# First layer of the edge networks as two f32r products over a stacked right side, and a node stage that runs phase by phase

## The chip, the cores and the metric

The kernel runs on one core of one Trainium2 chip, in one launch. The time is what the device takes for one execution, in microseconds (us); a later comparison is made between runs of both kernels on the same chip. Before the change the median of three runs is 4953.81 us (4952.58 to 4956.01).

## The reference

Two graph layers follow each other over the same 200000 edges and 12500 nodes, with 64 features a node, 64 and 9 features an edge, and 8 heads of 16. The edges are sorted by `dst`. The inputs of the first layer carry index 0 = `src` (the neighbour) and index 1 = `dst` (the node that collects). Cut to what matters:

```python
def tensor_product(x_e, sh, w, C):           # out[e,o] = w[e,o] * sum_{d,s} x[e,d] sh[e,s] C[d,s,o]
    acc = sh[:, 0:1] * (x_e @ C[:, 0, :])
    for s in range(1, S):                    # S = 9
        acc = acc + sh[:, s:s + 1] * (x_e @ C[:, s, :])
    return acc * w
def mlp2(x, w1, b1, w2, b2):
    return jax.nn.relu(x @ w1 + b1) @ w2 + b2

# first layer: attention over the edges
q = (x @ Wq).reshape(n, H, DQK)
wk = mlp2(edge_features, k_w1, k_b1, k_w2, k_b2)       # edge_features: [200000, 64]
wv = mlp2(edge_features, v_w1, v_b1, v_w2, v_b2)
k = tensor_product(x[edge_dst], edge_sh, wk, Cqk)      # [E, 128]
v = tensor_product(x[edge_dst], edge_sh, wv, Cv)       # [E, 128]
attn = jnp.einsum('ehd,ehd->eh', q[edge_src], k)
alpha = softmax of attn over the edges with the same edge_src
upd = jax.ops.segment_sum(v * alpha[..., None], edge_src) @ W_out
out = x @ W_self + upd
out = (out - out.mean(0)) * rsqrt(out.var(0) + eps) * gamma + beta   # over all nodes
x = layernorm(x + out)                                 # over a node's 64 features

# second layer: mean of the edge features, then three layers
agg = scatter_mean(edge_features, receiver, n)
y = relu(concat([agg, x]) @ W0 + b0)
y = relu(y @ W1 + b1)
y = y @ W2 + b2
x = layernorm(x + y)
```

(In the call, `edge_index` is the stack of `src` and `dst`, and the first layer unpacks it as `edge_dst, edge_src = edge_index`: the rows that are gathered are those of `src`, and the sums go to the sorted `dst`.)

## The kernel before

**Data.** 200000 edges are cut into 392 chunks (`NC`) of 512 edges (`CH`), a chunk into four tiles of 128 (`TC`). Edge features lie in memory by feature (64 rows), so a chunk's features are a 64x512 block; two chunks are loaded at once, the even one on partitions 0 to 63 and the odd one on 64 to 127 of `e2` (L459). The hidden layer of both edge networks (64 columns for the keys, 64 for the values) is one fp32 product, `w1[:, c%2, :]` by `e2`, where `w1[:, 0]` has the weights on the upper 64 rows and zeros below, and `w1[:, 1]` the other way round (L812). PE has two ways for 32-bit numbers here: plain fp32, and the type f32r, for which the kernel splits a number in a first part (`hi`, as f32r keeps it) and the rest (`lo`), and adds products of the parts.

**The loop.** `steps()` runs step t = −1, 0, 1, ... on every engine; eight chunks stand in a loop body. Step t works on chunk c = t+1 (turning x, products with the harmonics, hidden layer), on chunk t (tensor products, keys, values, scores), on t−6 (`LAG`; weights of the softmax, `weigh`, the segment matrices) and t−7 (the sums over segments). Every fourth step closes a group of four chunks and works out its segment maxima. Each engine goes through its own written order and waits on semaphores:

- PE: `sums` first half (L860, two products of 200 columns), `turned_x` (L802, four transposes of gathered x into `xbank`), `hidden` (L812), `sums` second half, `tensor_products` (L830, L832, L833: 56 f32r products of 256 columns), after odd chunks four transposes of `e2` (L818), `edge_weights` (L842 to L845: 16 products of 256 columns), and once or twice a group a transpose for the maxima.
- DVE: `products` (L688, two instructions of 1536 and 1024 columns, `z` = x times harmonics), `weigh` (L696), `query_weights` (L703, waits for the gathered queries), `hidden_rest` (L709), `z_rest` (the pair of L713, 1536 and 512 columns, and L722, 64x512), `keys_and_values` (L731, L734), `scores` (L741), the maxima (L751, L753) and L762, L763.
- ACT: `sums` (L611), `edge_weights` (L574), `weights` (L567), `hidden` (L588), `sums`, `maxima` (L617), `z_first_part` (L582), `hidden_first_part` (L603), `z_first_part`, `segments` (L627 four times, L632), `feature_rows` (L597).
- POOL: for each chunk eight gathers by indirect DMA, 128 rows each, four of x (L532, `gx`) and four of the queries (L537, `gq`), three chunks ahead (slots for four). Before a chunk's gathers it waits until PE has turned the x of the chunk that had the slot (`x_full`) and DVE has used its queries (`wkq_done`, the end of L703). In every fourth step it copies the next indices (L513) and in one of four it makes a look-up (L552).
- SP: stores a chunk's rows (L485), loads the harmonics (L448, L449; each row broadcast over 64 partitions, 1.15 MB a chunk), the features (L459), the targets (L466) and masks (L473).

The product of a step on PE needs what DVE made in the same step (`zlo`, L713 and L722); `keys_and_values` of step t comes behind the tensor products of step t.

**After the loop** the rows of the chunks are mended where a segment runs over a chunk's end, then gathered by node and turned (`o0`, the first layer's output, and `eh`, the mean of the edge features times its half of W0; 64 features in 128 rows, two halves of the nodes beside each other, 6400 columns). The last block (`fin2`, L1294 to L1392) is the node stage: mean and variance of `o0` over all nodes (L1363 reduces 6250 columns on DVE, L1321 squares them on ACT, `fold` adds the two halves on PE); from these a gain `st[:,7]` and a bias `st[:,9]`; then two turns of 8 blocks (`GN`) of 400 columns. A turn is a row of phases, each over its 8 blocks and 8 PSUM banks: `r` = x + bias (ACT, L1340), `y` = gain·o0 + r (DVE, L1381), `mean` (PE, a product with `mn`, which averages over features), `dd` = y − mean (DVE), `sq` (ACT), `var` (PE), `lg` = ln(var + eps) (ACT, L1346), `rs` = exp(−lg/2) (L1347), `x1` = dd·rs (DVE, L1385), `z0` (PE), `s0` = z0 + eh (DVE), `h0` = relu (ACT), `z1` (PE), `h1` = relu (ACT), `z2` (PE), `y2` = z2 + b2 + x1 (DVE), `mean2`, `dd2`, `sq2`, `var2`, `lg2`, `rs2` (L1351, L1352), `o` = dd2·rs2 (DVE, L1392), and SP stores `o`. All products of the stage are L1299, told apart by their operands; two buffers serve several phases (`y_` is also h1, `r_` also y2).

## Time and profile before

| | |
|---|---|
| median of three runs | 4953.81 us (4952.58 to 4956.01) |
| the profiled execution | 4955.06 us |
| its span (first to last instruction) | 4953.1 us |
| mean granted clock of PE | 0.973 |
| busy PE, DVE, POOL, ACT | 4700.8, 4062.8, 3598.5, 3281.4 us (95, 82, 73, 66%) |
| the loop's body | about 87 us to 4523 us |
| DMA | 1003 MB, 203 GB/s over the span |
| the gathers of x, of queries (L532, L537) | 1568 each, mean 1.080 and 1.016 us, 0.30 us of issue before each |
| the hidden layer's product (L812) | 392 times, two passes each |

A busy engine is one whose instructions of work overlap the time; the time in which it only decodes, waits or issues a DMA is not counted. Since matmuls are pipelined and their ends are modelled, the mean of 598 ns for a pass of L812 is longer than the distance between two starts, so prices of PE's instructions are read from distances between starts. [...] The busy share of an engine in the whole span mixes the loop with the stages before and behind it, which hold some 90 and 430 us.

### The profile page before, as it was taken

To read this page: it belongs to the slowest core of one execution; us is meant where nothing else is said; L and a number is where in the kernel's file an instruction comes from. 1 tells how busy PE (TensorE), PEld (TensorE's weight loads), DVE (VectorE), ACT (ScalarE), POOL (GpSimd) and SP (SyncE) were. 2 spreads that over 40 slices of the span, in tenths; PEclk is the share of its full clock that TensorE was granted. 3 is DMA by queue.
4 is the path that set the end of the run, shared out by engine and by line. 5 is a ranking of instruction groups with operands and counts; after the bars stand their busy time and mean duration, and the time that the engine had idled before them with its cause. 6 is when DMAs were issued, how large, how long until landed. Compare 5 with 4: busy or idle time off the path is not lost. (4 is left out here: it accounts for less than half of the span.)

```text
span 4953.1 us, 115236 instructions
## 1 busy us (share of the span) xinstructions
PE 4700.8 (95%) x35582; PEld 4437.3 (90%) x35582; DVE 4062.8 (82%) x5044; ACT 3281.4 (66%) x6495; POOL 3598.5 (73%) x3494
## 2 busy tenths in 40 slices
PE   6999999999999999999999999999999999998256
PEld 6899999999999999999999999999999999997243
DVE  4888888888888888888888888888888888886435
ACT  2566667777666666676776666666767766666127
POOL 3777777777777777777777777777777777773460
PEclk9999999999999999999999999999999999998578
DMA  8899999999999999999999999999999999996320
GB/s 220 184 220 219 217 216 217 217 217 215 218 216 217 215 218 217 215 218 216 218 214 219 216 215 217 217 217 215 218 216 217 214 219 217 215 217 147 92 63 27
DMA packets 679343, 1003.23 MB, mean 203 GB/s; under 512 B 105939, under 2 KB 364053, under 8 KB 679045
## 3 DMA queue, kind: packets, MB, share of 16 engines
q1 hardware_dynamic: 560740, 750.71, 69.1%
q0 software_dynamic: 112960, 242.16, 21.0%
q10 hardware_dynamic: 5600, 9.83, 0.7%
q8 instruction: 22, 0.36, 0.0%
q14 instruction: 21, 0.16, 0.0%
HBM read 823.43 MB, written 178.93 MB: 202 GB/s over the span
## 5 line engine op out<-in xcount | busy, mean ns | idle before, releaser
L830 PE MATMUL psum<-chi,zhi 128*128 128x256 f32 x7840 | 2193.1, 287 | 0.0
L833 PE MATMUL psum<-clo,zhi 128*128 128x256 f32 x7840 | 2116.8, 279 | 0.0
L532 POOL DMA_INDIRECT gx<-in_xg,idxs x1568 | 1693.8, 1080 | 474.7 <-issue 473.3
L537 POOL DMA_INDIRECT gq<-qtab,idxs x1568 | 1592.5, 1016 | 477.9 <-issue 477.6
L832 PE MATMUL psum<-chi,zlo 128*128 128x256 f32 x6272 | 1749.8, 279 | 0.0
L688 DVE TENSOR_TENSOR z<-psum,shb 128x1536 f32<-128x1536 f32 (+1 forms) x784 | 1132.5, 1486 | 428.6 <-PE psum L802 428.6
L830 PEld LDWEIGHTS psum<-chi,zhi 128*128 128x128 f32 x7840 | 1473.8, 188 | 2.0 <-issue 2.0
L833 PEld LDWEIGHTS psum<-clo,zhi 128*128 128x128 f32 x7840 | 1473.2, 188 | 0.0
L832 PEld LDWEIGHTS psum<-chi,zlo 128*128 128x128 f32 x6272 | 1179.5, 188 | 1.9 <-issue 1.9
L611 ACT ACTIVATE ot<-psum 128x400 f32<-128x400 f32 x784 | 399.3, 509 | 941.5 <-PE psum L860 940.1
L582 ACT ACTIVATE zhi<-z 128x1536 fp32r<-128x1536 f32 (+1 forms) x784 | 1007.5, 1285 | 1.6 <-DVE z L688 1.5
L713 DVE TENSOR_TENSOR zlo<-z,zhi 128x1536 fp32r<-128x1536 f32 (+1 forms) x784 | 930.6, 1225 | 0.0
L860 PEld LDWEIGHTS psum<-rv,seg 128*128 128x128 f32 x3136 | 539.5, 192 | 210.4 <-issue 110.6
L860 PE MATMUL psum<-rv,seg 128*128 128x200 f32 x3136 | 669.9, 337 | 20.0 <-ACT seg L632 15.2
L627 ACT ACTIVATE far<-drow,ndcol 128x128 f32<-128x128 bf16 x1568 | 499.5, 402 | 0.0
L842 PE MATMUL psum<-b2hl,ones 128*128 128x256 f32 x1568 | 455.8, 291 | 3.5 <-DVE hidlo L709 3.5
L844 PE MATMUL psum<-w2hi,hidlo 128*128 128x256 f32 x1568 | 441.3, 281 | 0.0
L843 PE MATMUL psum<-w2hi,hidhi 128*128 128x256 f32 x1568 | 440.8, 281 | 0.0
L845 PE MATMUL psum<-w2lo,hidhi 128*128 128x256 f32 x1568 | 440.6, 281 | 0.0
L574 ACT ACTIVATE ww<-psum 128x1024 f32<-128x1024 f32 x392 | 399.6, 1019 | 21.7 <-PE psum L845 21.7
L812 PE MATMUL psum<-e,w 128*128 128x512 f32 x784 | 404.3, 598 | 0.0
L597 ACT ACTIVATE rv<-psum 128x512 f32<-128x512 f32 x196 | 117.7, 600 | 341.1 <-PE psum L818 341.1
(210 smaller groups left out, 6273.5 us busy)
## 6 DMA issues: line engine op xcount, KB each, us to landing
shb<-in_shT SPq DMA_DIRECT2D x392, 640.0 KB
shb<-in_shT SPq DMA_DIRECT2D x392, 512.0 KB
rows<-ot SPq DMA_DIRECT2D x392, 416.0 KB
e<-in_eT SPq DMA_DIRECT2D x392, 128.0 KB
drow<-rankd SPq DMA_DIRECT2D x392, 128.0 KB
gx<-in_xg,idxs POOLq DMA_INDIRECT x1568
gq<-qtab,idxs POOLq DMA_INDIRECT x1568
qtab<-qs ACTq DMA_DIRECT2D x25, 256.0 KB, 6.0
```

The costliest lines, as they stand in the source:

```text
L532: nc.gpsimd.indirect_dma_start(out=gx[:, s, k, :], out_offset=None, in_=xg[:, :], in_offset=bass.IndirectOffsetOnAxis(ap=ids[:, k:k + 1], ...
L537: nc.gpsimd.indirect_dma_start(out=gq[:, s, k, :], out_offset=None, in_=qtab[:, :], in_offset=bass.IndirectOffsetOnAxis(ap=ids[:, TC + k:T ...
L582: f(zhi[:, s, j, :], z[:, j, :], ACT.Copy).then_inc(zhi_done, 1)
L627: f(far[:, k * P:(k + 1) * P], drow[:, s, k * P:(k + 1) * P], ACT.Abs, bias=ndcol[:, bass.ds(b.value() * TC + k, 1)]).then_inc(far_done, 1)
L688: v.tensor_tensor(z[:, j, :], xbank.unsqueeze(1).broadcast_to([P, n, CH]), shb[:, s, j, :], ALU.mult).then_inc(z_done, 1)
L713: rest = lambda j: v.tensor_tensor(zlo[:, s, j, :], z[:, j, :], zhi[:, s, j, :].bitcast(fp32), ALU.subtract).then_inc(zlo_done, 1)
L830: mm(tpb[:, k, :], zhi[:, s, j, e], chi[:, j, :], start=(j == 0), stop=False)
L832: mm(tpb[:, k, :], zlo[:, s, j, e], chi[:, j, :], start=False, stop=False)
L833: last = mm(tpb[:, k, :], zhi[:, s, j, e], clo[:, j, :], start=False, stop=(j == ST - 1))
L842: mm(wb[:, k, :], ones[:, :], b2hl[:, :], start=True, stop=False)
L844: mm(wb[:, k, :], hidlo[:, e], w2hi[:, :], start=False, stop=False)
L860: last = mm(gbank[:, 256 * k:256 * k + O + D + H], seg[:, s, t * P:(t + 1) * P], rv[:, b.slot(UN), t, :], start=True, stop=True)
```

## The change

**The loop.** The features are split in two parts as the other operands already are. `es` [128, 2, 512] is new: for chunk j of a pair, ACT copies the features' first part to the rows on which they lie (`features_first_part`, two 64x512 copies for each pair of chunks), and DVE writes the rest, features minus first part, to the other 64 rows (`features_rest`, two 64x512 subtractions). So a chunk's features stand on all 128 rows, first part on one half and rest on the other. The weights are repeated on both halves and split as well (`w1hi`, `w1lo`, both [128, 128] in f32r), and `hidden` on PE is two f32r products of 512 columns in place of one fp32 product. PE waits for `eslo_done` (the subtraction) in place of the load; SP's next load of `e2` waits for `eslo_done` in place of `h_full`. ACT makes its two copies in the step before an even chunk's hidden layer, ahead of `segments`; DVE makes its two in the same step, behind `z_rest` and ahead of `keys_and_values`. `es` and `w1hi`, `w1lo` take the place of `w1`; a second group of buffers is opened where the old `edges` group ended.

**The node stage.** The 16 blocks (`NN`) run in one go, each phase over all 16 with the 8 banks used twice; where PE writes a bank it waits for the reader of what stood there (`READS`). `y` is written by DVE straight into `xp` (gain·o0 + x; `r` is gone), and the mean is taken off in the product itself: `cmat` = identity − `mn`, so that `cy` = cmat·y gives the centred value, to which DVE adds the centred bias `cbias[:,0]`. In the second normalisation `cm2` = M2 times cmat (made once, by a transpose, a product and two ACT copies) gives z2 centred, and `mean2` is gone. `h1` moves from ACT to DVE. `cbias` is copied from its bank by DVE behind the 16 `y` instructions, and PE's `cy` waits for that copy (`st_d` 7). The sum over `o0` is collected by ACT's copies in the stage before (`accum_out` into `osum`), and DVE reduces 16 columns in place of 6250.

The order of DVE in the loop, in the step of an odd chunk c (the next one begins an even chunk's hidden layer), before:

```order
L709 TENSOR_TENSOR hidlo<-hid,hidhi 128x512
L713 TENSOR_TENSOR zlo<-z,zhi 128x1536
L713 TENSOR_TENSOR zlo<-z,zhi 128x512
L722 TENSOR_TENSOR zhi<-z,zhi 64x512
L731 TENSOR_TENSOR kq<-psum,ww 128x512
L734 TENSOR_TENSOR rv<-psum,ww 128x4x128
L741 TENSOR_REDUCE attn<-kq 128x32
```

and with the change (all lines are some 25 to 33 further down):

```order
L734 TENSOR_TENSOR hidlo<-hid,hidhi 128x512
L746 TENSOR_TENSOR zlo<-z,zhi 128x1536
L746 TENSOR_TENSOR zlo<-z,zhi 128x512
L755 TENSOR_TENSOR zhi<-z,zhi 64x512
L741 TENSOR_TENSOR es<-e,es 64x512 x2
L764 TENSOR_TENSOR kq<-psum,ww 128x512
L767 TENSOR_TENSOR rv<-psum,ww 128x4x128
L774 TENSOR_REDUCE attn<-kq 128x32
```

Two subtractions (`e` is `e2`) stand between the rest of `z` and the keys, in every second step; nothing else on DVE moved in the loop.

The order of PE in the node stage before, one turn of 8 blocks, which is run twice:

```order
L1294 MATMUL psum<-st,fold 128x2 x2
L1299 MATMUL psum<-y_,mn 128x400 x8
L1299 MATMUL psum<-sq_,mn 128x400 x8
L1299 MATMUL psum<-x_,m0x 128x400 x8
L1299 MATMUL psum<-dd_,m 128x400 x8
L1299 MATMUL psum<-y_,m 128x400 x8
L1299 MATMUL psum<-r_,mn 128x400 x8
L1299 MATMUL psum<-sq_,mn 128x400 x8
```

and with the change, once:

```order
L1331 MATMUL psum<-idn,m 128x128
L1333 MATMUL psum<-st,fold 128x2
L1336 MATMUL psum<-cmat,m2t 128x128
L1338 MATMUL psum<-st,fold 128x2
L1342 MATMUL psum<-bcol,cmat 128x2
L1354 MATMUL psum<-xp,cmat 128x400 x16
L1354 MATMUL psum<-sq_,mn 128x400 x16
L1354 MATMUL psum<-x_,m0x 128x400 x16
L1354 MATMUL psum<-sq_,m 128x400 x16
L1354 MATMUL psum<-dd_,cm 128x400 x16
L1354 MATMUL psum<-sq_,mn 128x400 x16
```

Seven products of 8 blocks, twice, have become six of 16 blocks; the three small products that prepare `cm2` and `cbias` are new. The diff, cut to its core:

```diff
-        w1 = eb("w1", [P, 2, P])
+        w1hi = eb("w1hi", [P, P], f32r)
+        w1lo = eb("w1lo", [P, P], f32r)
...
+                    v.tensor_copy(w1hi[:, :], w1[:, :]).then_inc(w_split, 1)
+                    dve.wait_ge(w_split, 7)
+                    v.tensor_tensor(w1lo[:, :], w1[:, :], w1hi[:, :].bitcast(fp32), ALU.subtract)
...
+            es = ms("es", [P, 2, CH], f32r)
...
-                            sp.wait_ge(h_full, c.value() - 2)
+                            sp.wait_ge(eslo_done, c.value() - 2)
...
+                    def features_first_part(c):
+
+                        act.wait_ge(e_in[c.r // 2 % 2], 32 * (c.turn(4) + 1))
+                        if c.old(2):
+                            act.wait_ge(h_full, c.value())
+                        for j, d in ((0, slice(0, D)), (1, slice(D, P))):
+                            f(es[d, j, :], e2[d, c.r // 2 % 2, :], ACT.Copy).then_inc(eshi_done, 1)
...
                             z_first_part(c, 1)
+                        if (c + 1).there() and c.r % 2 == 1:
+                            features_first_part(c + 1)
                         if b.there():
                             segments(b)
...
+                    def features_rest(c):
+                        dve.wait_ge(eshi_done, c.value() + 2)
+                        if c.old(2):
+                            dve.wait_ge(h_full, c.value())
+                        for j, d, other in ((0, slice(0, D), slice(D, P)), (1, slice(D, P), slice(0, D))):
+                            v.tensor_tensor(es[other, j, :], e2[d, c.r // 2 % 2, :], es[d, j, :].bitcast(fp32),
+                                            ALU.subtract).then_inc(eslo_done, 1)
...
                             z_rest(c)
+                        if (c + 1).there() and c.r % 2 == 1:
+                            features_rest(c + 1)
                         if t.there():
...
                     def hidden(c):
-                        s = c.r // 2 % 2
-                        pe.wait_ge(e_in[s], 32 * (c.turn(4) + 1))
+                        pe.wait_ge(eslo_done, c.value() + 1)
                         if c.old(1):
                             pe.wait_ge(hid_done, c.value())
                         if c.old(2):
                             pe.wait_ge(et_done, c.turn(2))
-                        mm(hbank, w1[:, c.r % 2, :], e2[:, s, :], start=True, stop=True).then_inc(h_full, 1)
+                        mm(hbank, w1hi[:, :], es[:, c.r % 2, :], start=True, stop=False)
+                        mm(hbank, w1lo[:, :], es[:, c.r % 2, :], start=False, stop=True).then_inc(h_full, 1)
 
...
-            MADE = {"pe": ("mean", "var", "z0", "z1", "z2", "mean2", "var2"),
-                    "act": ("r", "sq", "lg", "rs", "h0", "h1", "sq2", "lg2", "rs2"),
-                    "dve": ("y", "dd", "x1", "s0", "y2", "dd2", "o")}
+            MADE = {"pe": ("cy", "var", "z0", "z1", "z2", "var2"),
+                    "act": ("sq", "lg", "rs", "h0", "sq2", "lg2", "rs2"),
+                    "dve": ("y", "dd", "x1", "s0", "h1", "dd2", "o")}
...
-                                f(o0[:, cols(i, j)], banks[j][:, 0:W1C], ACT.Copy).then_inc(o0_copied, 1)
+                                f(o0[:, cols(i, j)], banks[j][:, 0:W1C], ACT.Copy,
+                                  accum_out=osum[:, bass.ds(i * G + j, 1)]).then_inc(o0_copied, 1)
...
+                READS = {"cy": "dd", "var": "lg", "z0": "s0", "z1": "h1", "z2": "dd2", "var2": "lg2"}
...
+                        t.transpose(banks[7][:, 0:P], m2[:, :], idn[:, :]).then_inc(centred_made, 1)
+                        pe.wait_ge(st_d, 1)
+                        t.matmul(banks[0][:, 0:2], fold[:, :], st[:, 0:2], start=True, stop=True).then_inc(st_pe, 1)
+                        pe.wait_ge(centred_made, 2)
+                        pe.wait_ge(centre_made, 1)
+                        t.matmul(banks[6][:, 0:P], m2t[:, :], cmat[:, :], start=True, stop=True).then_inc(centred_made, 1)
+                        pe.wait_ge(st_d, 3)
+                        t.matmul(banks[1][:, 0:2], fold[:, :], st[:, 2:4], start=True, stop=True).then_inc(st_pe, 1)
+
+                        pe.wait_ge(centre_made, 2)
+                        pe.wait_ge(centre_made, 3)
+                        t.matmul(banks[5][:, 0:2], cmat[:, :], bcol[:, :], start=True, stop=True).then_inc(st_pe, 1)
+
+                        before = None
+
+                        def product(name, lhsT, after, src):
+                            nonlocal before
+                            for j in range(NN):
+                                wait_made(pe, after, j)
+                                if j >= 8:
+                                    wait_made(pe, READS[name], j - 8)
+                                elif before:
+                                    wait_made(pe, READS[before], j + 8)
+                                t.matmul(bank_of(j), lhsT[:, :], src(j), start=True, stop=True).then_inc(made_by["pe"], 1)
+                            before = name
+
+                        of = lambda k: lambda j: W(k, j)
+                        pe.wait_ge(centred_made, 4)
+                        pe.wait_ge(st_d, 7)
+                        product("cy", cmat, "y", lambda j: xp[:, ncols(j)])
+                        product("var", mn, "sq", of("sq"))
+                        product("z0", m0x, "x1", of("x1"))
+                        product("z1", m1, "h0", of("sq"))
+                        product("z2", cm2, "h1", of("dd"))
+                        product("var2", mn, "sq2", of("sq"))
...
+                        each_block("dd", lambda j: f(W("sq", j), W("dd", j), ACT.Square))
+                        each_block("var", lambda j: f(W("sq", j), bank_of(j), ACT.Ln, bias=epsc[:, 0:1]))
+                        each_block("lg", lambda j: f(W("sq", j), W("sq", j), ACT.Exp, scale=-0.5))
+                        each_block("s0", lambda j: f(W("sq", j), W("dd", j), ACT.Relu))
+                        each_block("dd2", lambda j: f(W("sq", j), W("x1", j), ACT.Square))
+                        each_block("var2", lambda j: f(W("sq", j), bank_of(j), ACT.Ln, bias=epsc[:, 0:1]))
+                        each_block("lg2", lambda j: f(W("sq", j), W("sq", j), ACT.Exp, scale=-0.5))
...
+                        v.tensor_tensor(cmat[:, :], idn[:, :], mn[:, :], ALU.subtract).then_inc(centre_made, 1)
+                        v.tensor_copy(bcol[:, 1:2], mb[:, 2:3]).then_inc(centre_made, 1)
...
-                        ov = o0[:, :].rearrange("d (t p) -> d t p", p=P)[:, :, 0:ROWS_OK]
-                        v.tensor_reduce(st[:, 0:1], ov, AX.XY, ALU.add).then_inc(st_d, 1)
+                        v.tensor_reduce(st[:, 0:1], osum[:, :], AX.X, ALU.add).then_inc(st_d, 1)
...
+                        v.tensor_tensor(bcol[:, 0:1], st[:, 8:9], gb[:, 1:2], ALU.add).then_inc(centre_made, 1)
...
+                        each_block(None, lambda j: v.scalar_tensor_tensor(
+                            out=xp[:, ncols(j)], in0=o0[:, ncols(j)], scalar=st[:, 7:8], in1=xp[:, ncols(j)],
+                            op0=ALU.mult, op1=ALU.add))
+                        dve.wait_ge(st_pe, 3)
+                        v.tensor_copy(cbias[:, :], banks[5][:, 0:2]).then_inc(st_d, 2)
+                        dve.wait_ge(st_d, 7)
+                        each_block("cy", lambda j: v.tensor_scalar(W("dd", j), bank_of(j), cbias[:, 0:1], None, ALU.add))
+                        each_block("rs", lambda j: v.tensor_tensor(W("x1", j), W("dd", j), W("sq", j), ALU.mult))
+                        each_block("z0", lambda j: v.tensor_tensor(W("dd", j), bank_of(j), eh[:, ncols(j)], ALU.add))
+                        each_block("z1", lambda j: v.tensor_scalar(W("dd", j), bank_of(j), mb[:, 1:2], 0.0, ALU.add, ALU.max))
+
+                        each_block("z2", lambda j: v.scalar_tensor_tensor(
+                            out=W("x1", j), in0=bank_of(j), scalar=cbias[:, 1:2], in1=W("x1", j), op0=ALU.add, op1=ALU.add))
+                        each_block("rs2", lambda j: v.tensor_tensor(W("sq", j), W("x1", j), W("sq", j), ALU.mult))
```

## Rows read from the trace of the kernel before

**Rows 1.** Windows: us, busy (count) of PE, PEld, DVE, ACT, POOL; clock; DMA; GB/s.

```profile
1200.00:2200.00 1000.00, 1000.00 (x7798) 955.58 (x7797) 871.48 (x1059) 698.96 (x1388) 777.77 (x750) 1.00 0.98 216
```

**Rows 2.** Waits, 1000 to 4000 us: total, times, longest.

```profile
ACT ot L611 <- PE psum L860: 633.3, 264, 3.6
POOL gq L537 <- issue: 321.8, 1056, 0.3
...
DVE z L688 <- PE psum L802: 276.1, 264, 1.9
```

**Rows 3.** Windows of L802 alone, the second half of the loop.

```profile
2002.00:4522.50 2520.50, 133.27 (x888) 111.22 (x889) 1.00 0.98 216
```

**Rows 4.** POOL's timeline, 100 to 112: start, length, instruction, idle before.

```profile
104.32 2.41 POOL L537 DMA_INDIRECT gq<-qtab,idxs  x1 [0.31 <-issue]
...
110.85 0.94 POOL L532 DMA_INDIRECT gx<-in_xg,idxs  x1 [0.30 <-issue]
```

**Rows 5.** POOL's timeline, 212 to 240 us.

```profile
214.83 1.36 POOL L532 DMA_INDIRECT gx<-in_xg,idxs  x1 [0.31 <-issue]
...
226.68 1.35 POOL L532 DMA_INDIRECT gx<-in_xg,idxs  x1 [0.30 <-issue]
228.33 1.01 POOL L532 DMA_INDIRECT gx<-in_xg,idxs  x1 [0.30 <-issue]
...
237.58 1.35 POOL L532 DMA_INDIRECT gx<-in_xg,idxs  x1 [0.30 <-issue]
```

**Rows 6.** DVE's timeline of the same stretch.

```profile
213.62 2.35 DVE L713 TENSOR_TENSOR zlo<-z,zhi 128x1536 fp32r<-128x1536 f32 x2
...
225.42 2.39 DVE L713 TENSOR_TENSOR zlo<-z,zhi 128x1536 fp32r<-128x1536 f32 x2
227.84 0.68 DVE L722 TENSOR_TENSOR zhi<-z,zhi 64x512 fp32r<-64x512 f32 x1
...
236.33 2.40 DVE L713 TENSOR_TENSOR zlo<-z,zhi 128x1536 fp32r<-128x1536 f32 x2
```

**Rows 7.** DVE's timeline, 104 to 112 us.

```profile
104.16 2.35 DVE L713 TENSOR_TENSOR zlo<-z,zhi 128x1536 fp32r<-128x1536 f32 x2
```

**Rows 8.** Windows of L532 alone: 28 chunks and 7 chunks.

```profile
180.53:488.98 308.45, 114.58 (x112) 0.99 0.97 215
87.41:168.98 81.57, 29.61 (x28) 0.98 0.82 172
```

**Rows 9.** PE's timeline, 121 to 124.2 us.

```profile
123.58 0.90 PE L802 MATMUL psum<-idn,gx 128*128 128x128 f32 x3 [3.94 <-DMA gx<-in_xg,idxs]
```

**Rows 10.** PE's timeline, 2000.7 to 2004.2 us.

```profile
2001.18 0.28 PE L844 MATMUL psum<-w2hi,hidlo 128*128 128x256 f32 x1
2001.30 0.28 PE L845 MATMUL psum<-w2lo,hidhi 128*128 128x256 f32 x1
...
2002.52 1.02 PE L812 MATMUL psum<-e,w 128*128 128x512 f32 x2
2003.38 0.84 PE L860 MATMUL psum<-rv,seg 128*128 128x200 f32 x4
```

**Rows 11.** ACT by line and shape, 1200 to 2200 us: busy, mean ns, idle.

```profile
L603 ACT ACTIVATE hidhi<-hid 128x512 fp32r<-128x512 f32 x89 | 56.8, 638 | 0.0
```

**Rows 12.** DVE's timeline, node stage.

```profile
4821.75 6.66 DVE L1363 TENSOR_REDUCE st<-o 128x1 f32<-128x6250 f32 x1
...
4946.30 3.97 DVE L1392 TENSOR_TENSOR sq_<-dd_,rs_ 128x400 f32<-128x400 f32 x8 [7.75 <-ACT rs_ L1352]
```

**Rows 13.** PE's timeline, node stage, first turn.

```profile
4841.63 8.61 PE L1299 MATMUL psum<-y_,mn 128*128 128x400 f32 x16 [4.22 <-DVE y_ L1381]
4850.08 5.54 PE L1299 MATMUL psum<-sq_,mn 128*128 128x400 f32 x16
```

**Rows 14.** ACT's timeline, node stage, first turn.

```profile
4858.03 3.52 ACT L1347 ACTIVATE rs_<-lg_ 128x400 f32<-128x400 f32 x8
```

**Rows 15.** Windows, whole core, behind the long wait of PE.

```profile
124.00:128.00 4.00, 4.00 (x19) 2.97 (x18) 3.27 (x3) 1.56 (x2) 3.09 (x4) 0.62 0.23 63
```

More of the change, by code:

```diff
@@ L158, in gnn_kernel, with eb @@
         ndcol = eb("ndcol", [P, EC])
+        edges = ctx.enter_context(ExitStack())
+        def eb(name, shape, dt=fp32):
+            return edges.enter_context(nc.sbuf_tensor(name, shape, dt))
         load = sem("load")
@@ L168, in gnn_kernel @@
             ctp = ps("ctp", [P, ST, KV])
+            w1 = ps("w1", [P, P])
             w2 = ps("w2", [P, KV])
@@ L670, in _ @@
                     act.wait_ge(lastd_in, 16)
+                    features_first_part(Chunk(0, 0))
                     steps(act, step)
@@ L890, in _ @@
                     steps(pe, step)
+        edges.close()
         edges.close()
@@ L1278, in _ @@
                     def _(sp):
-                        def turn(i):
-                            for j in range(GN):
-                                wait_made(sp, "o", i, j)
-                                sp.dma_start(out[:, ncols(i, j)], W("sq", j)).then_inc(y_s[j], 16)
-                        turns_of(sp, NN // GN, turn)
+                        for j in range(NN):
+                            wait_made(sp, "o", j)
+                            sp.dma_start(out[:, ncols(j)], W("sq", j)).then_inc(y_s[j % GN], 16)
                         for j in range(GN):
@@ L1290, in _ @@
                         t = nc.tensor
-                        for k in range(2):
-                            pe.wait_ge(st_d, 1 + 2 * k)
-                            t.matmul(banks[k][:, 0:2], fold[:, :], st[:, 2 * k:2 * k + 2], start=True, stop=True).then_inc(st_pe, 1)
-                        def product(name, lhsT, after, src, i):
-                            for j in range(GN):
-                                wait_made(pe, after, i, j)
-                                t.matmul(bank_of(j), lhsT[:, :], W(src, j), start=True, stop=True).then_inc(made_by["pe"], 1)
```

87 lines of the change are left out of this document (26 added, 61 removed).

## The prediction

> **What bounds the kernel now.** I read the slices of the page first: from the second to the 36th all engines show the same digits, so nine tenths of the span are one loop over 392 chunks of 512 edges. Then the view by stages: in 1000 us of that loop PE is busy for all 1000, DVE for 871, ACT for 699, POOL for 778, at full granted clock [rows 1]. A busy PE alone says little, so the waits come next: in the middle 3000 us no row has PE waiting for anybody, while ACT and DVE wait for PE once a chunk, 2.4 and 1.05 us, and POOL's one entry is 0.3 us of issue ahead of each instruction [rows 2]. 222 chunks take 2520.5 us, 11.353 each (four transposes a chunk, 888 of them), and the stretch ends where the last chunk's begin, at 4522.5 [rows 3]. So PE sets the loop. But 750 POOL instructions with 0.3 us in front are 225 us beside the 778 busy: POOL has no gap either. That is what the reader must not pass over.
>
> Why POOL is full needs its order of time. A gather takes 0.94 us and 0.30 of issue, 1.25 in all [rows 4]. Eight a chunk are 10.0 us; one look-up (L552, the same price) in four chunks adds 0.31 and one index copy in four 0.1, together 10.4. The rest is holding: the gathers at 214.83 and 226.68 took 1.36 and 1.35 us, and each ended 0.22 us after the pair of L713 on DVE in whose time it began (213.62 + 2.35, 225.42 + 2.39) [rows 5, 6]. So did the one at 104.32, which took 2.41 us because it began at the pair's start, 104.16 [rows 4, 7]. L713 has two inputs in SBUF. Each chunk has one such pair, and with a gather every 1.25 us one of them always begins in it. The cheapest hold costs 0.42 us and 0.07 on the next gather, 0.49; the dearest 1.47 + 0.07. POOL therefore needs between 10.9 and 11.95 us a chunk, by where its gathers fall against DVE. It has been seen at two places: 28 chunks (112 gathers of x) in 308.45 us, 11.02, when nothing stopped it and it gained on PE; and 7 chunks in 81.57 us, 11.65, near the start [rows 8]. In that stretch PE had to wait for gathered rows, 3.94 us at 123.58 [rows 9].
>
> **The change in the loop.** *PE.* The fp32 product of L812 goes (two passes, from 2002.52 to 2003.38: 0.86 us) and two f32r products of 512 columns come. The trace has f32r products of 256 columns alone, 0.12 us apart [rows 10]; twice the columns is 0.24 each at most, less where a part of the 0.12 is overhead: 0.43 to 0.47 for both, I take 0.45. Should f32r of 512 columns cost what fp32 does, nothing is gained; that end stays in the range. PE's chunk falls by 0.41 to 10.94 us, 157 us over the 382 chunks that follow the start.
> *DVE.* Every second chunk gets two 64x512 subtractions from SBUF to SBUF of the kind of L722, 0.68 us and 0.61 when they follow each other: 0.61 a chunk on 9.89 (0.871 x 11.353) makes 10.50, under 10.94. Of the 1.05 us that DVE waits for PE, 0.61 and 0.41 go: it is just not late. In the steps where a subtraction meets the segment maxima it has 0.8 us too much and gives it back in the next, and PE wants its results (`kq`, `rv`) only after the transposes, products and sums at the head of the next step. I cost it at nothing; if that cover is too thin, a few tenths of a us a chunk, up to 40 us.
> *ACT.* Two copies of 64x512 in every second chunk at the price of L603, 0.64 us [rows 11]: 7.9 + 0.6 = 8.5 us, and 1.3 us in one step is inside the 2.4 it waits.
> *SP.* The wait in `features` moves from `h_full` to `eslo_done`, both long past when the wait for `et_full` behind it ends; nothing moves. The bytes stay. Their share is 0.98 [rows 1]; at 10.94 us it would be 1.02, and I can't exclude that landings get late then.
> *POOL.* Nothing is added or taken. But PE now asks for a chunk every 10.94 us and POOL gives one in 10.9 at the very best.
>
> **How fast POOL gives.** Between two L713 pairs POOL does a whole number of instructions, since the one that meets the pair is let go at its end. In the DVE step of 11.80 us (213.62 to 225.42) it did nine, 11.85 us; in that of 10.91 (to 236.33) eight and the copy, 10.90 us [rows 5, 6]. That is 34 in four chunks where 33 are needed: it gains on PE. With 0.41 less the steps are 11.39 and 10.50. Nine cost 9 x 1.25 + 0.49 = 11.74, more than either. So eight a step, 32 where 33 are needed; four chunks take 33/8 = 4.125 steps: 4.125 x 10.94 / 4 = 11.28 us a chunk. The lead that POOL has is used up within some tens of chunks, and from there PE waits for rows. Chunk 10's gathers start at 180.53, where the 308.45 us of [rows 8] begin. The last chunk's transposes then start at 180.53 + 381 x 11.28 + the lead that a chunk's rows need; that was 12.7 us at 123.58 (its first gather began at 110.85, [rows 4, 9]), and I take 13: 4491, 31 us earlier than 4522.5.
>
> The added subtractions have two inputs in SBUF as well. The gather behind a held one begins at 228.33 inside L722 (227.84, 0.68 long), and takes 1.01 us [rows 5, 6]: the nearest row to the new case puts the added hold at 0 to 0.07, which I take. The far end is their whole 0.61 us a chunk, in the last but one rival. [...]
>
> **The node stage.** The sum over `o0` is collected by the copies (0.2 us each, beside gathers that pace that stage), so the reduction of 6.66 us at 4821.75 falls to 0.2 [rows 12]; small DVE instructions, a product and two ACT copies ahead of the squares take 1 us of it back: -5.4.
> From the last statistic (4840.26) to the end of the last `o`, 4946.30 + 3.97 = 4950.27 [rows 12], it is 110.0 us, two turns of seven products. PE does 8 blocks in 5.4 us at the upper clock, and in 8.61 at a turn's start, where it comes from rest [rows 13]: 16 blocks are 10.75, from rest 13.9. After: 16 `y` 9.2 (PE must not start before `cbias` has been read, behind all of them; this eats what the dropped `r` gives); `cy` 13.9; `var` 10.75; last logarithm, table, first exponential and `x1` 3.05; `z0`, again from rest, 13.7; `z1`, `z2`, `var2` 32.25; last logarithm and table 1.9, 16 exponentials 7.1 (3.52 for 8, [rows 14]), last `o` 0.6. Sum 93, so -17. The bounds are all from rest or none: +13, -6. The stage and the statistics together -23 (-29 to -10).
>
> **Sum.** The profiled execution took 4955.06 us, 1.25 above the median of 4953.81. 4955 - 31 - 23 = 4901.
>
> **Rivals.**
> *PE stays the bound.* The holds fall at their cheapest, 10.9 < 10.94: -157 - 23 = 4775. For it: 11.02 was seen over 28 chunks. Against it: the count above. 0.16.
> *POOL at 11.02 again:* 180.53 + 381 x 11.02 + 13 = 4392, so -130 - 23 = 4802. For it: PE's waits stretch some steps to 11.8, in which nine fit. (Transfers at a share of 1.0 would be 11.13, between this and the forecast.) 0.20.
> *The holds get dearer: slower than before.* Once POOL is the last, DVE runs at a fixed distance behind it, as in the stretch of 11.65 us, and the pair can meet a gather at its dear end each time; or the subtractions cost POOL their whole 0.61 a chunk, 11.02 + 0.61 = 11.63. 180.53 + 381 x 11.65 + 13 = 4632, +110 - 23 = 5042. PE's waits also lower its clock, to 0.62 over the 4 us behind the long one [rows 15], but PE has time to spare there. It decides from 11.42 us a chunk on, where 193.5 + 381 x 11.42 - 23 is today's 4522.5. For it: the start is the one place where PE was faster than POOL. Against it: `weigh` (L696) was not yet in the loop there, so the holds came at another phase. 0.25.
> *The change doesn't do what it says* (f32r at 512 columns no faster): 4932. 0.04.
>
> **Numbers.** Forecast, POOL as the bound at 11.15 to 11.39 us a chunk, 4850 to 4945: 0.35. The rest as above. The range 4778 to 5010 leaves out half of the first rival and the far part of the slower one. A measurement of this kernel can tell 0.2%, 10 us, from no change: faster by more than that 0.70 (forecast nearly whole, both fast rivals, a part of the failed one), within it 0.06, slower 0.24.
>
> **What would show it.** L847 and L848 together 0.43 to 0.47 us. In the loop a new wait of PE, the transposes for `gx`, some 0.3 us a chunk; POOL still without a gap; 32 to 33 POOL instructions between four L746 pairs. If PE shows no wait, the first rival holds. Above 11.42 us a chunk, look whether the held gathers take 1.36 or 2.4 us. I am wrong altogether if PE waits for DVE or ACT.

## The result: 3.8% slower, and the profile after

The changed kernel takes 5141.73 us (median of 4, 5138.4 to 5145.76), the kernel before 4953.69 us: a ratio of 1.038, with a 95% interval of 1.0364 to 1.0395. The forecast was 4901 us, with a range of 4778 to 5010. The profiled execution spans 5138.3 us, 185.2 more than before.

The loop first. These are the windows views of the changed kernel: 1200 to 2200 us of the whole core (columns as in [rows 1]), and then L838 alone, PE's transposes of x (L802 before), over 360 chunks (PE, PEld, clock, DMA share, GB/s).

```profile
1200.00:2200.00 1000.00, 951.08 (x7432) 935.21 (x7430) 880.32 (x1093) 722.97 (x1406) 758.42 (x713) 0.97 0.92 207
```
```profile
301.90:4604.10 4302.20, 216.02 (x1440) 180.12 (x1440) 0.96 0.91 206
```

PE is no longer always busy (951 against 1000 in [rows 1]), nor is any other engine. 4302.2 / 360 = 11.951 us a chunk against 11.353 [rows 3]: 215 us more in these chunks, while the stages behind the loop are 25 us shorter (405.5 us from the start of the last chunk's transposes to the end, 430.6 before). The waits in the middle 3000 us name a guest that [rows 2] do not have:

```profile
ACT ot L633 <- PE psum L896: 590.7, 252, 4.6
...
ACT ot L633 <- issue: 196.3, 31, 8.3
PEld psum L896 <- ACT ot L633: 161.6, 31, 7.2
PE psum L896 <- ACT ot L633: 148.1, 31, 6.7
DVE z L713 <- PE psum L838: 123.2, 186, 1.2
...
POOL gx L546 <- DVE ww L728: 95.2, 31, 3.3
DVE rv L721 <- ACT rv L581: 93.9, 31, 5.0
```

31 times in 3000 us is once in 8 chunks, once a turn of the loop. ACT stands still ahead of its first instruction of the turn (L633, L611 before) with "issue" as the cause, that is, with nothing of the program that it waits for; PE and DVE then wait for ACT, and POOL for DVE. PE waits for nobody else in this stretch. ACT's timeline at the turn with the longest of these gaps (start, length, instruction, idle before), and PE's beside it:

```profile
2021.83 0.66 ACT L682 ACTIVATE signs<-grow,nodeh 128x448 bf16<-128x448 int32 x1
2022.39 0.19 ACT L682 ACTIVATION_READ_ACCUMULATOR signs<-grow,nodeh  x1
2030.86 0.51 ACT L633 ACTIVATE ot<-psum 128x400 f32<-128x400 f32 x1 [8.28 <-issue]
```
```profile
2031.41 1.70 PE L896 MATMUL psum<-rv,seg 128*128 128x200 f32 x4 [6.72 <-ACT ot L633]
```

Between these two instructions of ACT lies the branch back to the loop's head. What is done in that time stands in the table of DMA queues (packets, MB, share of 16 engines' span), of the changed kernel in 1000 to 4000 us:

```profile
q1 hardware_dynamic: 350939, 471.77, 70.3%
q0 software_dynamic: 68250, 146.03, 21.1%
q14 instruction: 156, 1.28, 0.2%
```

156 packets of 8192 B in 31 turns are five a turn. The kernel before has no q14 row in this stretch, and 21 packets in its whole page, 251 the changed one. The records of single packets in the trace place them: in 45 of 45 turns exactly one packet starts in ACT's gap, 4.1 us behind the branch (median). It takes 0.48 us, and ACT goes on 1.35 us after it has landed. This looks as if ACT fetched its program anew in every turn, which experiments 1 and 2 test. What passes in the 4.1 us ahead of the packet no run shows. The trace's records of ACT count 303 instructions from one branch to the next before and 317 after (14 more, from the two copies in each of four pairs of chunks and their waits), and ACT's loop begins 20 instructions later. The time behind the branch until ACT's next instruction, one of its sequencer's included, is 0.21 us before and 5.9 us (median) after.

The other parts, in the changed kernel. PE's hidden layer, DVE's added pair, and the node stage's products, each from its engine's timeline:

```profile
2001.59 0.60 PE L838 MATMUL psum<-idn,gx 128*128 128x128 f32 x4
2001.94 0.48 PE L847 MATMUL psum<-es,w1hi 128*128 128x512 f32 x1
2002.26 0.40 PE L848 MATMUL psum<-es,w1lo 128*128 128x512 f32 x1
2002.50 0.84 PE L896 MATMUL psum<-rv,seg 128*128 128x200 f32 x4
```
```profile
2020.80 1.40 DVE L741 TENSOR_TENSOR es<-e,es 64x512 fp32r<-64x512 f32 x2
```
```profile
5052.03 12.75 PE L1354 MATMUL psum<-xp,cmat 128*128 128x400 f32 x32 [8.20 <-DVE cbias L1430]
5064.62 10.91 PE L1354 MATMUL psum<-sq_,mn 128*128 128x400 f32 x32
```

The two f32r products take 0.56 us (2001.94 to 2002.50) where the fp32 one took 0.86 [rows 10]: 0.24 for the second, but 0.32 for the first, which follows the transposes. It also begins sooner behind their start, 0.35 us (2001.59 to 2001.94) where the fp32 product began 0.43 behind (to 2002.52, [rows 10]) in the kernel before:

```profile
2002.09 0.60 PE L802 MATMUL psum<-idn,gx 128*128 128x128 f32 x4
```

So from the transposes to the sums PE needs 0.91 us in place of 1.29, 0.38 less.

### The profile page after: what moved, and what is told of

The parts are those of the page before. It is cut to its first block and busy times, and to the rows that moved or that the text cites. A ratio compares the mean times of both kernels' runs of the same rounds, so it can differ in the third digit from the quotient of the medians.

```text
span 5138.3 us, 116471 instructions
## 1 busy us (share of the span) xinstructions
PE 4673.0 (91%) x35555; PEld 4543.1 (88%) x35555; DVE 4289.5 (83%) x5440; ACT 3528.5 (69%) x6878; POOL 3688.8 (72%) x3494
## 5 line engine op out<-in xcount | busy, mean ns | idle before, releaser
L866 PE MATMUL psum<-chi,zhi 128*128 128x256 f32 x7840 | 2241.4, 292 | 0.6 <-DVE rv L767 0.6
L869 PE MATMUL psum<-clo,zhi 128*128 128x256 f32 x7840 | 2159.5, 284 | 0.0
L551 POOL DMA_INDIRECT gq<-qtab,idxs x1568 | 1686.6, 1076 | 477.8 <-issue 477.5
L868 PE MATMUL psum<-chi,zlo 128*128 128x256 f32 x6272 | 1783.9, 284 | 0.0
L866 PEld LDWEIGHTS psum<-chi,zhi 128*128 128x128 f32 x7840 | 1516.4, 193 | 1.7 <-issue 1.3
L869 PEld LDWEIGHTS psum<-clo,zhi 128*128 128x128 f32 x7840 | 1510.7, 193 | 0.0
L633 ACT ACTIVATE ot<-psum 128x400 f32<-128x400 f32 x784 | 399.4, 509 | 1209.2 <-PE psum L896 915.0
L868 PEld LDWEIGHTS psum<-chi,zlo 128*128 128x128 f32 x6272 | 1213.5, 193 | 0.3
L896 PE MATMUL psum<-rv,seg 128*128 128x200 f32 x3136 | 708.4, 351 | 242.0 <-ACT ot L633 226.8
L721 DVE TENSOR_TENSOR rv<-rv 128x512 f32<-128x512 f32 x392 | 268.2, 684 | 169.2 <-ACT rv L581 169.2
L764 DVE TENSOR_TENSOR kq<-psum,ww 128x512 f32<-128x512 f32 x392 | 271.1, 692 | 108.3 <-PE psum L869 97.4
```

Source lines behind the costliest of these rows:

```text
L551: nc.gpsimd.indirect_dma_start(out=gq[:, s, k, :], out_offset=None, in_=qtab[:, :], in_offset=bass.IndirectOffsetOnAxis(ap=ids[:, TC + k:T ...
L866: mm(tpb[:, k, :], zhi[:, s, j, e], chi[:, j, :], start=(j == 0), stop=False)
L868: mm(tpb[:, k, :], zlo[:, s, j, e], chi[:, j, :], start=False, stop=False)
L869: last = mm(tpb[:, k, :], zhi[:, s, j, e], clo[:, j, :], start=False, stop=(j == ST - 1))
L896: last = mm(gbank[:, 256 * k:256 * k + O + D + H], seg[:, s, t * P:(t + 1) * P], rv[:, b.slot(UN), t, :], start=True, stop=True)
```

## The experiments

Two theories stood against each other for the stall. *Place:* ACT keeps only some pieces of its program, a guess that no trace shows directly; whether a loop body fits depends on where it begins. *Length:* 317 instructions are too many anywhere. A third is that the stall isn't instruction loading at all, but comes from the transfers or from POOL.

**1. The changed kernel with its loop moved** (`after_pad60`).

```diff
+                    for _ in range(60):
+                        act.sem_inc(act_passed, 1)
                     act.wait_ge(lastd_in, 16)
```

> The changed kernel, with 60 semaphore increments put on ACT ahead of the loop and nothing else. Theory 1 (place of the loop's code): in the changed kernel ACT stands still for 5.6 to 7.9 us behind the branch of every turn of the loop (8 chunks), while two pieces of 8192 B come over the instruction queue, five in each turn; before there were none. The loop of ACT has become 317 instructions instead of 303 and begins 20 later, and now reaches into one piece more than the engine keeps. 60 instructions of shift move its beginning over a piece's edge, and the body fits again: no gap behind the branch, no packets on the instruction queue during the loop, and the time is what the rest of the change makes of it: 4901 us if POOL's rate sets the loop (11.28 us a chunk), about 4775 to 4800 us if PE still does (10.94 to 11.02). Theory 2 (length alone): 317 instructions are too many at any place; the time stays 5140 us. Theory 3 (the stall isn't instruction loading, but DMA traffic or POOL's holds): 5140 us as well, and the packets stay or go without the gap following them.

Measured: 4959.42 us (4941.3 to 4964.73), ratio 1.0015 (1.0006 to 1.0024). 60 instructions that compute nothing take 182 us off (5141.73 to 4959.42). The table of queues has no q14 row from 1000 to 4000 us (22 packets in all), ACT's "issue" row is gone, and PE has a new one:

```profile
ACT ot L633 <- PE psum L898: 604.5, 276, 4.0
...
DVE z L715 <- PE psum L840: 198.4, 201, 5.4
PEld psum L840 <- issue: 75.0, 40, 4.6
PE psum L840 <- DMA gx<-in_xg,idxs: 63.2, 30, 4.3
```
```profile
306.30:4400.80 4094.50, 225.24 (x1440) 179.19 (x1440) 0.99 0.97 216
```

The length theory is refuted, and the third with it: nothing that the loop computes or transfers was touched, and packets and gap went together. The pace is 4094.5 / 360 = 11.374 us a chunk, and PE waits for gathered rows: the wait that the prediction named. The expected 4901 us for this case was missed by 58. The profiled execution is the fastest of this kernel, 4941.3 us, 18 under the median, so the pace of a usual execution may be up to 18 / 392 = 0.05 us a chunk longer than this.

**2. The kernel before with its loop moved** (`before_pad34`): the same edit with 34, its loop untouched.

> The kernel before, with 34 semaphore increments put on ACT ahead of the loop, so that its loop (still 303 instructions) ends where that of the changed kernel ends. Theory 1: the body now reaches into one piece more, ACT stands still for 5.5 to 8 us behind each of 48 branches, PE waits some 4 us of it and runs at the lower clock behind it: 5100 to 5230 us, though nothing in the loop is changed. Theory 2 (length alone) and theory 3: 4954 us, as before.

Measured: 5236.99 us, ratio 1.0576 (1.056 to 1.0593), a little over the expected. Its waits and queues:

```profile
ACT ot L611 <- issue: 176.0, 30, 6.9
```
```profile
q14 instruction: 152, 1.25, 0.1%
```

So nothing of the change is needed for the stall; 34 instructions ahead of the loop are enough. Here too one packet starts in each of 45 gaps, and ACT goes on 1.36 us after it has landed. 5.7% is more than the changed kernel lost. The pace is 4367.6 / 360 = 12.132 us a chunk, 6.2 us a turn over the 11.353 of before, and 47 turns of that make 293 us, near the 285 that the time rose by. The changed kernel had a wait for rows that the stall could cover; the kernel before, in which PE waits for no gather in this stretch, had none.

**3. The size of the pieces** (`before_pad162`): the same with 162, which is 128 more. If a shift by 128 brings the body to a like place, the stall is back, about 5240 us with five packets a turn; if not, the kernel stays at 4953 us without them.

> The kernel before, with 162 semaphore increments on ACT ahead of the loop, 128 more than in the kernel with 34 that took 5237 us. [...]

Measured: 5234.08 us, ratio 1.0568 (1.0546 to 1.0589), and again five packets a turn:

```profile
q14 instruction: 153, 1.25, 0.2%
```

A shift of 128 instructions repeats the loss to 3 us, and the packets lie at the same places: the five of a turn start 1, 10, 28, 161 and 279 instructions behind the branch at 34 and at 162 (medians of 46 turns, counted in the trace's records of ACT; the second is 10.5 at 34), in the changed kernel, whose loop begins 14 less far on than at 34, 1, 10, 46, 175 and 300. The last three are 125.5 instructions apart in the mean at 34 and 162, and 127 in the changed kernel. From these distances and the shift, 128 instructions to a packet of 8192 B are an estimate. All five places fit one rule, which is worked out from them and not measured directly: edges every 128 instructions, no packets where the body touches three of the pieces between them, and packets where it touches four. It fits if the loop of before begins 48 to 81 instructions into a piece; then 303 instructions from there touch three pieces and 34 or 162 further on four, and 317 touch four 20 further on and three 80 further on. Longer shifts and other sizes weren't run, and how much of its program ACT keeps no run shows.

**4. The node stage alone** (`node_alone`): the hunks from the statistics on, the loop of before.

> The kernel before with the new node stage and the sum collected by the copies, its loop untouched. By the prediction's working the stage and the statistics give 23 us (10 to 29): 4931 us. Rival: the waits on the bank's readers and on the bias eat the gain: 4945 to 4955 us. The loop's pace must stay at 11.353 us a chunk, with no packets on the instruction queue.

Measured: 4933.3 us against 4952.29, ratio 0.9964 (0.9951 to 0.9978), with the loop's pace at 4087.2 / 360 = 11.353. The time is 19 us less, and the stages behind the loop gave more than that: from the start of the last chunk's transposes to the end they take 405.9 us in place of 430.6, 24.7 less. The last chunk's transposes start 3.7 us later than before, at 4526.2. In the last chunks POOL's look-up came late, ACT waited for its rows and PE for ACT:

```profile
4512.14 0.67 ACT L658 ACTIVATE signs<-grow,nodeh 128x448 bf16<-128x448 int32 x1 [7.04 <-DMA grow<-in_dnow,rslot]
```
```profile
4514.55 1.70 PE L860 MATMUL psum<-rv,seg 128*128 128x200 f32 x4 [6.10 <-ACT ot L611]
```

The kernel before has no such wait there. Why POOL comes later in a loop that wasn't changed is open.

**5 to 7. What sets the loop without the stall.** All three start from the kernel of experiment 1, and each leaves out a part of the computation: the look-up of the right rows, the rest of the features, the rest of `z`.

Look-up off POOL (`no_lookup`):

```diff
-                            nc.gpsimd.indirect_dma_start(
-                                out=grow[:, :], out_offset=None, in_=dnow.rearrange("(r c) -> r c", c=SR),
-                                in_offset=bass.IndirectOffsetOnAxis(ap=rslot[:, 0:1], axis=0)).then_inc(row_in, 16)
...
+                            sp.wait_ge(row_slot, fetch + 1)
...
+                            sp.dma_start(grow[:, :], dnow.rearrange("(r c) -> r c", c=SR)[0:P, :]).then_inc(row_in, 16)
```

> The changed kernel with the 60 increments (4959 us, 11.374 us a chunk), in which POOL no longer makes the look-up (one indirect DMA of 1.25 us in four chunks, 0.31 us a chunk); SP loads fixed rows of the same size in its place, so the bytes stay and the look-up is left out of the computation. Theory A (POOL's rate sets the loop): 11.37 - 0.31 = 11.06 us a chunk, just above PE's own 11.02: 4825 to 4850 us. Theory B (the transfers set it, at a share of 0.97): same bytes, 4950 to 4965 us.

Subtractions cut (`no_rest`):

```diff
-                            v.tensor_tensor(es[other, j, :], e2[d, c.r // 2 % 2, :], es[d, j, :].bitcast(fp32),
+                            w = CH if isinstance(c.i, int) else 1
+                            v.tensor_tensor(es[other, j, 0:w], e2[d, c.r // 2 % 2, 0:w], es[d, j, 0:w].bitcast(fp32),
```

> The changed kernel with the 60 increments, in which the two subtractions of features_rest are cut to one column each inside the loop (the rest of the features is left out of the computation). Theory A as the prediction has it (between two L746 pairs POOL does a whole number of instructions, the subtractions hold it 0 to 0.07 us): 4940 to 4960 us, hardly less than 4959. Theory A2 (the added subtractions hold POOL for a good part of their 0.61 us a chunk): 11.37 - 0.2 to 0.35, 4825 to 4880 us. Theory B: 4950 to 4965 us.

One input in SBUF (`one_input`):

```diff
-                        rest = lambda j: v.tensor_tensor(zlo[:, s, j, :], z[:, j, :], zhi[:, s, j, :].bitcast(fp32),
-                                                         ALU.subtract).then_inc(zlo_done, 1)
+                        rest = lambda j: v.tensor_scalar(zlo[:, s, j, :], z[:, j, :], 0.001, None,
+                                                         ALU.mult).then_inc(zlo_done, 1)
```

> The changed kernel with the 60 increments, in which the pair of z_rest (L746 on DVE) scales z instead of subtracting its first part: one input in SBUF in place of two, same outputs in shape and place (the rest of z is left out of the computation). Theory A: the pair no longer holds POOL (0.49 us or more a chunk), POOL needs some 10.9 us or less and PE's own 11.02 us is the bound: 4820 to 4830 us, and no gather of over 1.3 us begins in the pair. Theory B: 4950 to 4965 us. If DVE were the bound in truth, its time would fall here as well: then POOL's gathers would still show holds of 1.36 us.

Measured: 4798.6 us (ratio 0.9686, 0.9669 to 0.9702), 4932.31 us (0.9963, 0.9949 to 0.9977) and 4803.8 us (0.9699, 0.9683 to 0.9716). The transposes of 360 chunks, in this order of kernels:

```profile
304.70:4273.70 3969.00, 216.04 (x1440) 180.14 (x1440) 1.00 0.99 223
```
```profile
302.10:4393.50 4091.40, 225.12 (x1440) 180.99 (x1441) 0.99 0.99 216
```
```profile
298.40:4267.40 3969.00, 216.04 (x1440) 180.12 (x1441) 1.00 0.98 223
```

Two quite different reliefs of POOL, one instruction in 33 or a shorter hold, lead to the same 11.025 us a chunk, in which PE waits for no gather, while the DMA engines move more per second than ever (share 0.99, 223 GB/s). So POOL's rate set the loop at 11.37, PE's own is 11.025, and the transfers set neither. Both times lie under the lowest expected ones, by 26 and 16 us. Those had been counted from 4959 us, the median of experiment 1, while the pace of 11.374 belongs to its profiled execution, 18 us faster. The subtractions leave the pace at 11.365 in the profile. By the medians they cost more, 27 us (4959.42 to 4932.31), under the expected 4940 to 4960. Spread over 392 chunks that is 0.07 us a chunk, just the upper end of what the prediction allowed. The profiled executions are 12.6 us apart (4941.3 and 4928.68): 3 in the 360 chunks, 4 ahead of them and 7 in the last 11, less 1.5 behind the loop. So the subtractions cost at most 0.07 us a chunk, and these runs don't say how much less.

**8. Half of the look-ups behind the loop** (`late`), a kernel that computes everything: POOL fetches 47 of them in the mend stage.

```diff
...
+            find = (m, None if first else i) if k % GC == 0 else None
+            step(Chunk(i, R0 + k), find, m if first and k == 1 else None, (m, i) if first and k == 3 else None)
...
+                    for k in range(TURNS):
+                        if k >= RING:
+                            pool.wait_ge(late_counted, k - RING + 1)
+                        nc.gpsimd.indirect_dma_start(
+                            out=lgrow[:, k % RING, :], out_offset=None, in_=dnow.rearrange("(r c) -> r c", c=SR),
+                            in_offset=bass.IndirectOffsetOnAxis(ap=rlate[:, k:k + 1], axis=0)).then_inc(late_in[k % RING], 16)
                     pool.wait_ge(r1_in, 16 * BT)
```

> A version that computes everything: the changed kernel with the 60 increments, in which every second look-up (47 of 98) leaves the loop. ACT still finds its row in the loop (into a column of its own), POOL fetches the rows behind the loop, in the mend stage, where it otherwise waits 37 us for DVE, and ACT counts there. If POOL's rate sets the loop, POOL has 8.125 instructions a chunk instead of 8.25. By the rule of whole instructions between two L746 pairs (8 in a step) a chunk takes 8.125 / 8 steps of 11.02 us, 11.19: -70 us in the loop; by mean prices (8.125 x 1.363 us = 11.07) it takes 11.07 to 11.1, or PE's own 11.02: -105 to -135 us. Behind the loop 47 look-ups are 59 us in a gap of 37: +22 us, a little more for ACT's counts. Together 4959 - 70 + 22 = 4911 by the rule, 4850 to 4875 by mean prices. Theory B (transfers): 4980.

Measured: 4944.29 us (ratio 0.9984, 0.9975 to 0.9993). The pace fell to 4056.5 / 360 = 11.268, far from the 11.07 of mean prices and nearer to the 11.19 of whole instructions: 38 us. Behind the loop it cost 43 us (447.2 from the last chunk's transposes to the end, 403.7 in experiment 1) and not 22. A part of this is time in which DVE's long instructions hold POOL's fetches there as well: of the 47, 11 took 1.40 to 3.80 us, and each of these ended 0.74 to 0.83 us behind the DVE instruction of 1.8 to 3.4 us in which it began. All 47 took 59.1 us, 15 more than at 0.94 each. In the same stage of the next kernel (`late_bias`), a scan on DVE and the fetch that begins in it:

```profile
4602.48 3.42 DVE L1095 TENSOR_TENSOR_SCAN st_<-dec,nu 72x1568 f32<-72x1568 f32 x1
```
```profile
4602.86 3.80 POOL L992 DMA_INDIRECT lgrow<-in_dnow,rlate  x1 [0.30 <-ACT lsign L1047]
```

The fetch took 3.80 us and ended 0.76 us behind the scan, where others beside no such instruction took 0.94. Of the loop's gain nothing is left between the profiled executions (4941.3 and 4940.36 us), and 15 us between the medians (4959.42 and 4944.29).

**9 and 10. The bias behind the first `y`** (`late_bias`, `node_bias`): PE's first product of the node stage waited 8.20 us for a copy that DVE made behind all 16 `y`.

```diff
+                            if j == 0:
+                                dve.wait_ge(st_pe, 3)
+                                v.tensor_copy(cbias[:, :], banks[5][:, 0:2]).then_inc(st_d, 2)
```

> The same, and in the node stage DVE copies the bias from its bank behind the first y instead of behind all 16, so that PE's first centring product need not wait for the sixteenth y (it waits 8.20 us for that copy in the new node stage). The products (0.7 to 1.0 us each) then follow the y (0.55 each): 6 to 8 us less than the version without it. Rival: DVE's waits on the bank in mid-row cost what is won: 0 to 2 us.

> The kernel before with the new node stage alone (4933.3 us against 4952.3), and the bias copied behind the first y. The loop stays at 11.353 us a chunk. PE's first product starts some 7.5 us earlier: 4925 to 4928 us, the lowest of the versions that compute everything. Rival: 4933 us, if the later phases and not the first product set the stage.

Measured: 4935.16 us with the late look-ups (ratio 0.9973, 0.9963 to 0.9984), 9 less than without; and on the loop of before 4928.48 us, ratio 0.995 (0.9936 to 0.9964), beside 0.9964 without. From the last chunk's transposes to the end it takes 398.9 us, 7 less than in experiment 4. This last kernel, the old loop, the new node stage and the copy moved, has the lowest time of those that compute everything, though its interval still overlaps that of experiment 4. PE's wait there:

```profile
4835.15 7.60 PE L1316 MATMUL psum<-xp,cmat 128*128 128x400 f32 x16 [0.37 <-DVE cbias L1394]
```

## Why the prediction was wrong

**The step that failed** is ACT's: "Two copies of 64x512 in every second chunk at the price of L603, 0.64 us [rows 11]: 7.9 + 0.6 = 8.5 us, and 1.3 us in one step is inside the 2.4 it waits." As busy time this holds (ACT is busy 757 of 1000 us in experiment 1). What it left out is that added instructions are code too: 14 more in the body and 20 ahead of it put the loop where ACT stands still for 5.9 us behind the branch of each of 47 turns. The rivals asked for waits, engines and holds; none asked where in ACT's program the loop begins. A turn lost 8 x (11.951 - 11.025) = 7.4 us against PE's own pace. Of these 4.8 are PE's wait for ACT (148.1 / 31 in the waits above). In each turn from 1000 to 4000 us PE's granted clock, as a share of its full one, is also 0.5 for one stretch of 6.8 us, which begins while PE waits and goes on behind it (from 2027.98 to 2034.81 at the turn shown, where PE starts again at 2031.41). This bears on the other 2.6, which aren't taken apart further.

**The slower rival**, 5042 us through dearer holds, had the right sign by the wrong mechanism: in the changed kernel PE waits for no gather from 1000 to 4000 us, and once a turn POOL waits for DVE instead (95.2 us in 31 times). The stall lets POOL catch up. The two losses cover each other, which is why removing the stall gave 182 us and not the 7.4 x 47 = 348.

**The forecast's mechanism** shows in experiment 1: POOL as the bound with 11.28 forecast and 11.374 measured, inside 11.15 to 11.39, PE waiting for `gx` at the transposes. But the forecast's gain in the loop was wrong even with the stall gone. The last chunk's transposes start at 4535.8 us and not at 4491; that is 13 us later than the 4522.5 of before, not 31 earlier. The 0.09 us a chunk makes 36 of these 45, and it comes from a price that was low where I took the cheapest hold. In POOL's timeline of that kernel, with the DVE pairs at 2427.73 and 2438.24:

```profile
2428.34 1.96 POOL L551 DMA_INDIRECT gq<-qtab,idxs  x1 [0.30 <-issue]
...
2439.47 1.35 POOL L551 DMA_INDIRECT gq<-qtab,idxs  x1 [0.30 <-issue]
```
```profile
2427.73 2.35 DVE L748 TENSOR_TENSOR zlo<-z,zhi 128x1536 fp32r<-128x1536 f32 x2
...
2438.24 2.37 DVE L748 TENSOR_TENSOR zlo<-z,zhi 128x1536 fp32r<-128x1536 f32 x2
```

Both gathers end 0.21 or 0.22 us behind their pair, as in [rows 5, 6], but one begins earlier in it. Over the 246 pairs from 1200 to 4000 us each had exactly one gather in flight at its end, which took 1.66 us in the mean, against 1.57 before. The index copy was priced too high, 0.1 us a chunk: at 234.35 in the trace of before it took 0.22 us, and the next gather began 0.38 us behind the last instead of 0.30, 0.02 us a chunk.

**PE's gain** was 0.33 us a chunk (11.353 to 11.025) and not 0.41. The pair of products takes 0.56 us, outside the 0.43 to 0.47 of the prediction, since the first costs 0.32 behind the transposes; that bound was built from products that follow products of their own kind. But the first also begins 0.08 us sooner, so that the stretch from the transposes to the sums is 0.38 us shorter, nearly the 0.41. The 0.05 us between 0.38 and 0.33 lie elsewhere in PE's chunk and aren't explained.

**DVE and the subtractions**: at most 0.07 us a chunk (experiment 6), where the prediction took 0 to 0.07. Its row for this, the gather at 228.33, begins 0.49 us into a subtraction of 0.68 us, near its end. In experiment 7 gathers that begin at the head of such a subtraction take 1.46 us, so the small price depends on the place and isn't a property of the short subtraction. **The node stage**: right in the sum. Behind the last chunk's transposes 24.7 us were gained against 23 forecast; the 93 us of phases came out as 91.5 (4837.03 to 4928.55 in experiment 4). That the time fell by 19 fits with the late look-up in the last chunks, which put off the end of the loop by 3.7 us. PE's wait for `cbias` was there with 8.20 us; experiment 10 shows that 7 of them could be had.

**What the change is worth** with the loop moved by 60 instructions (experiment 1): +0.15%, or 7 us more. By the medians that is the 19 us of experiment 4 gained and, as the difference, some 26 us lost in a loop whose faster product only moves the wait to POOL.

## What to carry to other kernels

Instructions added to this loop cost more than their time: with 14 more in ACT's body and 20 ahead of it ACT stood still for 5.9 us a turn, and 60 more ahead of it, which compute nothing, took 182 us off. So count the packets of the instruction queue inside the loop (156 in 3000 us here, none before), and look at the time behind its branch, before looking at any other wait. If they are there, shift the loop by some instructions before judging the change; the kernel before lost 5.7% by 34 instructions outside its loop. And where two engines are both full, as PE and POOL here, a gain on one is worth what the other has to spare, here nothing: with the stall gone the loop takes 11.374 us a chunk against 11.353 before, though PE's own pace is 11.025.

## What was not expected of the hardware

- ACT's loop of 303 instructions ran without a packet of the instruction queue at one place and with five of 8192 B a turn at two others, 34 and 162 instructions further; the gap behind the branch was 0.21 us there and 5.4 and 5.5 us here (medians).
- In each of those gaps exactly one packet of the instruction queue started, and ACT's next instruction came 1.35 to 1.36 us (medians of three kernels) after it had landed.
- Behind each pair of DVE subtractions with two inputs in SBUF (experiment 1) one POOL gather ended 0.21 to 0.23 us later, 242 of 246 times; in the other four it ended 0.84 us later. With one input in SBUF (experiment 7) the pair takes 1.31 us instead of 2.35. Gathers of over 1.3 us fell from 1.08 a chunk to 0.50, and none of these begins in the pair; all 128 begin at the head of the single 64x512 subtraction behind it, which has two inputs in SBUF, and take 1.45 or 1.46 us. So here the short subtraction held a gather as well, where the gather met its head:

```profile
2013.95 1.46 POOL L551 DMA_INDIRECT gq<-qtab,idxs  x1 [0.30 <-issue]
```
```profile
2013.90 0.69 DVE L757 TENSOR_TENSOR zhi<-z,zhi 64x512 fp32r<-64x512 f32 x1
```
